# A graph layer with mixture of experts: graph weight applied to the gathered sums, Gram matrix, norms and router woven into the gather stage

## The chip, the core and the metric

The kernel runs on one core of one Trainium2 chip. The metric is the device time of one execution in microseconds; compared are medians of several executions. One execution is recorded by the profiler, and all rows below come from it.

## What is computed

One layer on 3125 nodes with 256 features and 53125 directed edges (self loops among them), the edges sorted by destination. The reference, cut to its core:

```python
xn = _layernorm(x)
# graph branch: GCNConv, then norm and relu
dinv = rsqrt(degree)                       # degree: edges that end in a node
h = xn @ W.T
out = segment_sum(dinv[src] * dinv[dst] * h[src], dst) + b
g = relu(layer_norm(out, gamma, beta))
# mixer branch: attention over features, per head
q, k, v = split(xn @ w_qkv + b_qkv)
attn = softmax(scale * k.T @ v)            # 64 x 64 per head
m = xn + attn applied to q
m = m + gelu(layernorm(m) @ w_fc1 + b_fc1) @ w_fc2 + b_fc2
x = x + g + m
# mixture of experts: 8 experts 256 -> 1024 -> 256, the two likeliest per node
xt = layernorm(x); top2 = top_k(softmax(xt @ Wr + br), 2)
x = x + sum over top2 of weight * expert(layernorm(xt))
```

The segment sum is linear, so the product with W may stand before it (on h) or behind it (on the sums).

## The kernel before

Nodes are 25 tiles of 128 rows (T). Edges are 52 groups of 1024 (G), each of eight gathers of 128 rows of 1 KB (GT). The program is written engine by engine: each of PE, DVE, ACT, POOL and SP has its own list of instructions, and semaphores tie them together. The order on an engine is the order in which the code is written, loops mostly rolled.

1. *Start* (0 to 44 us): SP loads edges, x and weights; DVE turns destinations into window offsets, takes the moments of x (L1166) and normalises it (L1135), five tiles at a time.
2. *Tile loop* (44 to 131): for each tile PE transposes x (L826), adds to the degree histogram with one-hot matrices that DVE makes (L1188 and L1190, L819), adds to the Gram matrix x^T x and the column sums (L832, L833), and multiplies x with the graph weight (L839). ACT copies x and h.
3. *Table* (131 to 147): the counts are copied (L1195), made into dinv, h is scaled with it (L1208 on DVE, L655 on ACT), SP stores it as the DRAM tensor `h_table` (L450), and POOL makes the first gather from it.
4. *Attention* (140 to 155) turns the Gram matrix into a 256 x 256 matrix by which every tile of x is then multiplied (the query step, L921).
5. *Gathers, first half* (172 to 502): two groups go with one query tile; 32 blocks of expert weights are loaded, cut into two 16-bit halves (DVE L1274, ACT) and stored again by SP.
6. *Gathers, mixer loop* (502 to 812, last add at 838): one tile of the mixer's hidden layer (L943, 36 matmuls, and L952, 18) goes with each group (L906).
7. *Norms and router* (839 to 914): for five chunks of five tiles DVE adds norm and relu of the graph branch to `xn` (L1417, L1420, L1423) and takes its moments (L1428); ACT and PE make the router's logits (copied at L728). Meanwhile SP loads the cut weights of the eight experts, 16 loads of 1 MB (L483), then stores `y_sum` and `x_rows` (L490, L492).
8. *Routing* (914 to 970): DVE ranks experts and finds each node's slot. L1518 stands behind a wait for the stored rows. POOL gathers expert rows, PE transposes them.
9. *Experts and output* (970 to 1382): 56 windows of 128 rows (L1033, L1045), then the output copy.

In stages 5 and 6 a group passes through four engines. `window_hot` (DVE, L1253) makes one-hot matrices of the destinations for each half group; `gather` (POOL, L536) fills one of four ring slots of eight rows blocks; `group` (PE, L906) sums both halves into one PSUM bank, 16 matmuls; `add_window` (DVE) copies the indices of a later group into `idx_s` (L1264) and adds the sum to two tiles of the accumulator `acc` (L1266, L1267). POOL's gather of group g waits for the copied indices (`idx_ready`), for the ring slot and for the half sums (`halves_summed`), and in the middle of each group it signals the one before as landed (`groups_ready`). If a group's destinations span more than two tiles, a flag `wide_i` is read after the last gather and everything is done in another way; it isn't with this input.

`wall` is one large SBUF tensor. It holds the working buffers up to the end of the gathers and then the experts' weights, which is why these are loaded late.

## Time and profile before

| what | us |
|---|---|
| median of three runs (1388.98 to 1394.88) | 1390.32 |
| the profiled execution | 1383.99 |
| its span, first to last instruction | 1381.9 |
| PE busy in the span | 986.1 (71%) |
| DVE busy | 685.5 (50%) |
| ACT busy | 387.0 (28%) |
| POOL busy | 565.9 (41%) |

The time of an execution holds 2.1 us beside the span in the profiled one. PE, PEld, DVE, ACT, POOL and SP are TensorE's matmuls and its weight loads, VectorE, ScalarE, GpSimd and SyncE. A busy time counts what an engine executes, not what it waits for; L536 is line 536 of the program above. A row of the view by stretch has: start and end, length, busy us (and count) of PE, PEld, DVE, ACT and POOL, PEclk, the mean busy share of the DMA engines, and GB/s moved.

### The profile page before, as it was taken

To read this page: it belongs to the slowest core of one execution; us is meant where nothing else is said; L and a number is where in the kernel's file an instruction comes from. 1 tells how busy PE (TensorE), PEld (TensorE's weight loads), DVE (VectorE), ACT (ScalarE), POOL (GpSimd) and SP (SyncE) were. 2 spreads that over 40 slices of the span, in tenths; PEclk is the share of its full clock that TensorE was granted. 3 is DMA by queue.
4 is the path that set the end of the run, shared out by engine and by line. 5 is a ranking of instruction groups with operands and counts; after the bars stand their busy time and mean duration, and the time that the engine had idled before them with its cause. 6 is when DMAs were issued, how large, how long until landed. Compare 5 with 4: busy or idle time off the path is not lost.

```text
span 1381.9 us, 29456 instructions
## 1 busy us (share of the span) xinstructions
PE 986.1 (71%) x7711; PEld 786.1 (57%) x7712; DVE 685.5 (50%) x1722; ACT 387.0 (28%) x1018; POOL 565.9 (41%) x539
## 2 busy tenths in 40 slices
PE   0798436466466568787878781943899999899993
PEld 0686224344344456665666661842777777777773
DVE  5776324543343334344444437847555555555551
ACT  1233312220111112111121210620444444444441
POOL 0000567666676555565556530001233333434321
PEclk9999567778777788998899886555899999999997
DMA  8000447765565432322333226910233333323324
GB/s 217 8 0 27 146 137 265 231 214 180 160 190 165 143 99 83 91 87 84 87 87 91 83 59 266 353 61 15 47 58 57 53 57 58 58 51 58 58 47 116
DMA packets 91128, 150.30 MB, mean 109 GB/s; under 512 B 25158, under 2 KB 65181, under 8 KB 91038
## 3 DMA queue, kind: packets, MB, share of 16 engines
q0 software_dynamic: 30720, 69.24, 20.2%
q1 hardware_dynamic: 59776, 80.30, 18.0%
q10 hardware_dynamic: 606, 0.45, 0.2%
q8 instruction: 12, 0.20, 0.1%
q14 instruction: 14, 0.11, 0.0%
HBM read 115.87 MB, written 37.28 MB: 111 GB/s over the span
## 4 chain that ended last, share of the span: by engine, by line
PE 60%; issue 15%; DVE 11%; another core or an unknown queue 6%; DVEq 3%; DMA 1%; ACT 1%; SPq 1%; POOLq 0%; ACTq 0%; POOL 0%
PE bank L1033 14%; PE bank L1045 11%; PE bank L906 11%; PE bank L943 6%; PE bank L952 5%; PE bank L832 2%; PE bank L839 2%; PE bank L1001 2%; PE bank L1014 2%; DVE wall L1253 1%; PE bank L819 1%; PE bank L953 1%; DVEq L1265 1%; DMA wall<-in_L_ffn_W 1%
## 5 line engine op out<-in xcount | busy, mean ns | idle before, releaser
L536 POOL DMA_INDIRECT wall<-h_table,idx_s x416 | 415.5, 999 | 374.0 <-DVE idx_s L1264 130.5
L1033 PE MATMUL bank<-acc,wall 128*128 128x128 f16 x2688 | 340.7, 224 | 0.1
L1045 PE MATMUL bank<-wall,acc 128*128 x1344 | 321.9, 275 | 2.9 <-DVE acc L1601 2.2
L906 PE MATMUL bank<-wall 128*128 (+1 forms) x832 | 234.9, 441 | 81.3 <-DVE wall L1253 57.8
L906 PEld LDWEIGHTS bank<-wall 128*128 128x128 f32 x832 | 180.6, 223 | 129.9 <-issue 101.2
L1033 PEld LDWEIGHTS bank<-acc,wall 128*128 x2688 | 223.8, 98 | 45.4 <-issue 0.7
L580 POOL DMA_INDIRECT y_sum<-acc,dest_i x56 | 89.5, 1597 | 228.1 <-DVE acc L1610 195.7
L772 ACT ACTIVATE acc<-bank,acc 128x128 f32<-128x128 f32 x448 | 121.6, 382 | 180.3 <-PE bank L1033 177.0
L1045 PEld LDWEIGHTS bank<-wall,acc 128*128 128x128 f16 x1344 | 130.1, 97 | 7.9 <-issue 3.3
L573 POOL DMA_INDIRECT xn<-x_rows,take_i x56 | 59.1, 1056 | 178.7 <-DVE take_i L1572 163.2
L943 PE MATMUL bank<-wall 128*128 128x128 f16 x900 | 80.6, 248 | 56.0 <-issue 54.1
L943 PEld LDWEIGHTS bank<-wall 128*128 128x128 f16 x900 | 67.4, 113 | 69.1 <-issue 63.7
L1264 DVE COPY idx_s<-wall (+1 forms) x48 | 8.7, 182 | 185.7 <-remote 128.9
L711 ACT ACTIVATE wall<-bank,vcol 128x128 f32<-128x128 f32 x150 | 41.4, 375 | 144.7 <-PE bank L943 114.3
L952 PE MATMUL bank<-wall 128*128 128x256 f16 x450 | 72.2, 323 | 2.4 <-issue 2.0
L1601 DVE TENSOR_TENSOR acc<-acc 128x1024 f16<-128x1024 f32 x56 | 68.4, 1221 | 8.4 <-ACT acc L777 8.4
L1253 DVE TENSOR_TENSOR wall<-wall,iota_f 128x512 f32<-128x512 f32 x104 | 67.0, 684 | 2.0 <-PE bank L906 2.0
L777 ACT ACTIVATE acc<-acc 128x1024 f16<-128x1024 f32 x56 | 59.2, 1057 | 12.9 <-ACT acc L772 12.8
L952 PEld LDWEIGHTS bank<-wall 128*128 128x128 f16 x450 | 51.3, 115 | 19.9 <-issue 4.2
L693 ACT ACTIVATE wall<-bank 128x256 f32<-128x256 f32 x25 | 9.6, 383 | 186.2 <-remote 165.7
L1608 DVE COPY dest_i<-slot_dest 128x1 int32 (+1 forms) x56 | 8.6, 154 | 94.8 <-PE bank L1045 79.4
L721 ACT ACTIVATE wall<-wall 128x768 f16<-128x768 f32 x24 | 20.2, 843 | 121.4 <-remote 109.6
(306 smaller groups left out, 1235.0 us busy)
## 6 DMA issues: line engine op xcount, KB each, us to landing
wall<-in_L_ffn_W SPq DMA_DIRECT2D x32, 512.0 KB
w_pair<-wall SPq DMA_DIRECT2D x32, 512.0 KB
wall<-w_pair SPq DMA_DIRECT2D x16, 1024.0 KB, 18.5
acc<-in_L_ffn_b SPq DMA_DIRECT2D x56, 128.0 KB
wall<-h_table,idx_s POOLq DMA_INDIRECT x416
h_table<-acc SPq DMA_DIRECT2D x5, 640.0 KB, 6.0
y_sum<-xn SPq DMA_DIRECT2D x5, 640.0 KB, 8.5
x_rows<-acc SPq DMA_DIRECT2D x5, 640.0 KB, 4.2
```

The source lines that it names most:

```text
L536: g.indirect_dma_start(ring[:, slot * GT + j, :], None, table, bass.IndirectOffsetOnAxis(ap=idx_s[:, slot, j:j + 1].bitcast(U32), axis=0)) ...
L573: g.indirect_dma_start(xe[a], None, x3rows, bass.IndirectOffsetOnAxis(ap=take_i[:, a:a + 1].bitcast(U32), axis=0)).then_inc(xe_in[a], 16)
L580: g.indirect_dma_start(ysum, bass.IndirectOffsetOnAxis(ap=dest_i[:, a:a + 1].bitcast(U32), axis=0), ys[a], None, compute_op=ALU.add).then_ ...
L772: ins = s.activation(h_f[a][:, m * P:(m + 1) * P], bank[2 * a + m // 4][:, m % 4 * P:(m % 4 + 1) * P], ACT.Gelu, bias=bcol[:, m:m + 1], sc ...
L777: s.activation(h_pair[a][0], h_f[a], ACT.Copy).then_inc(hidden_hi, 1)
L906: ins = mm(bank[0][:, 0:D], hot[h][:, j, :], ring[:, g % SLOTS * GT + (h * half + j), :], start=(h == 0 and j == 0), stop=(h == 1 and j == ...
L943: ins = mm(bank[2 + m // 4][:, m % 4 * P:(m % 4 + 1) * P], fc1_pair[:, k, m * P:(m + 1) * P, wh], hnT[xh][:, k * P:(k + 1) * P], start=(n ...
L952: mm(bank[5][:, 0:D], h1[xh][:, m * P:(m + 1) * P], fc2_pair[:, m, :, wh], start=(m == 0 and wh == 0 and xh == 0), stop=False)
L1033: ins = mm(bank[2 * a + m // 4][:, m % 4 * P:(m % 4 + 1) * P], pairs[:, e, k, wh, m * P:(m + 1) * P], xeT[a][xh][:, k * P:(k + 1) * P], st ...
L1045: ins = mm(bank[4 + a][:, 0:D], h_pair[a][xh][:, m * P:(m + 1) * P], pairs[:, e, K + m * D // BLK, wh, m * D % BLK:m * D % BLK + D], start ...
L1253: v.tensor_tensor(hot[h], lo_f[:, g, h * (GT // 2):(h + 1) * (GT // 2)].unsqueeze(2).to_broadcast([P, GT // 2, P]), iota_f[:, :].unsqueeze ...
L1601: v.tensor_tensor(h_pair[a][1], h_f[a], h_pair[a][0], ALU.subtract).then_inc(hidden_lo, 1)
```

## The change

- **Table.** The table holds the normalised x times dinv, without the graph weight; no product stands before the gathers. The weight is applied by `turn` to pairs of finished tiles of `acc`: PE transposes them, ACT copies, PE multiplies, DVE adds the bias. The dictionary TURNED names the group behind which each pair stands.
- **Histogram.** It comes first. Its one-hots are made two groups at a time, with the 16 edges as the innermost, contiguous direction (L1210, L1211), and the moments of x, their scales and the edge windows stand between them on DVE. ACT normalises x (`normal1`).
- **Gram matrix.** Ten tiles stand before the gathers on PE, five behind each of groups 0, 1 and 2. The attention chain stands at groups 3 to 6, the queries, two a group, at 7 to 19, the mixer from group 20 on.
- **Norms and router.** `normed` (DVE, ACT) and `route` (PE, ACT) take six chunks of 5, 5, 5, 5, 3 and 2 tiles behind groups 25, 33, 39, 47, 50 and 52, and one group later (NORMED, ROUTED).
- **POOL.** Gathers take their offsets from `src_i` itself; `idx_s`, L1264 and `groups_ready` are gone, PE waits for the landed rows itself. The flag is read before the first gather, and also covers whether tiles are finished when TURNED takes them (LIMITS; they are, with this input).
- **Experts.** All 16 loads stand in SP's list when the last `turn` is done, ahead of the last chunk's stores; those of the earlier chunks stand before.
- The loops over groups and tiles are written out.

```diff
+    TURNED = {16: (0, 1), 17: (2, 3), 18: (4, 5), 19: (6, 7), 32: (8, 9), 36: (10, 11), 37: (12, 13), 38: (14,),
+              45: (15, 16), 46: (17, 18), 47: (19,), 50: (20, 21, 22), 52: (23, 24)}
+    LIMITS = ((16, 6), (19, 8), (32, 10), (36, 15), (45, 20), (50, 23))
+    NORMED = {25: 0, 33: 1, 39: 2, 47: 3, 50: 4, 52: 5}
+    ROUTED = {26: 0, 34: 1, 40: 2, 48: 3, 51: 4, 53: 5}
...
+                if g_ == G:
+                    sp.wait_ge(turned, len(PAIRS))
+                    sp.wait_ge(groups_added, G)
+                    sp.wait_ge(mix_added, T)
+                    for e in range(E):
+                        load_pairs(e)
+                if g_ in NORMED:
+                    store_rows(NORMED[g_])
             sp.dma_start(ysum[T * P:T * P + P, :], xn[:, 0, :]).then_inc(base_stored, 16)
 
...
-            def gather(g_, slot, turn_before):
-
-                held(pool, passed, halves_summed, 2 * g_ + 2)
-                held(pool, passed, idx_ready, g_ + 1)
-                for j in range(GT):
-                    g.indirect_dma_start(ring[:, slot * GT + j, :], None, table,
-                                         bass.IndirectOffsetOnAxis(ap=idx_s[:, slot, j:j + 1].bitcast(U32), axis=0)).then_inc(gathered[slot], 16)
-                    if j == GT // 2 - 1 and turn_before is not None:
-                        held(pool, passed, gathered[slot - 1], turn_before * (16 * GT))
...
+            for g_ in range(G):
+                if g_ >= SLOTS:
+                    pool.wait_ge(halves_summed, 2 * (g_ - SLOTS) + 2)
+                for j in range(GT):
+                    e = g_ * GT + j
+                    g.indirect_dma_start(ring[:, g_ % SLOTS * GT + j, :], None, table,
+                                         bass.IndirectOffsetOnAxis(ap=src_i[:, e:e + 1].bitcast(U32), axis=0)).then_inc(gathered[g_ % SLOTS], 16)
...
+            def normal1(c):
+
+                act.wait_ge(scale1_ready, c + 1)
+                for t in range(c * CHUNK, (c + 1) * CHUNK):
+                    ins = s.activation(xn[:, t, :], xn[:, t, :], ACT.Identity, bias=bias1[:, t:t + 1], scale=rstd[:, t:t + 1])
+                ins.then_inc(ln1_done, 1)
...
+            def gram_tile(t):
+                if t % CHUNK == 0:
+                    pe.wait_ge(ln1_done, t // CHUNK + 1)
                 for k in range(K):
...
-                histogram(t)
-                for k in range(K):
-                    mm(bank[0][:, k * D:(k + 1) * D], xs[a][:, k * P:(k + 1) * P], xs[a], start=False, stop=False, skip_group_check=True)
-                    ins = mm(bank[1][:, k:k + 1], xs[a][:, k * P:(k + 1) * P], ones[:, 0:1], start=False, stop=False, skip_group_check=True)
-                ins.then_inc(xs_used, 1)
-                held(pe, passed, xT_ready, t + 1)
...
+            def group(g_):
+
+                pe.wait_ge(gathered[g_ % SLOTS], (g_ // SLOTS + 1) * (16 * GT))
+                if g_ > 1:
+                    pe.wait_ge(groups_added, g_ - 1)
+                half = GT // 2
+                for h in range(2):
+                    pe.wait_ge(hot_ready, 2 * g_ + h + 1)
+                    for j in range(half):
+                        ins = mm(bank[g_ % 2][:, 0:D], hot[h][:, j, :], ring[:, g_ % SLOTS * GT + (h * half + j), :],
+                                 start=(h == 0 and j == 0), stop=(h == 1 and j == half - 1))
+                    ins.then_inc(halves_summed, 1)
+
...
+            def turn(g_):
+
+                pe.wait_ge(groups_added, min(g_, G))
+                pe.wait_ge(wT_ok, 2)
+                routed_so_far = sum(at < g_ for at in ROUTED)
+                if routed_so_far:
+                    pe.wait_ge(lg_ready, routed_so_far)
+                for p, tiles in pairs_at(g_):
+                    for u, t in enumerate(tiles):
+                        for k in range(K):
+                            ins = t_.transpose(bank[6][:, u * D + k * P:u * D + (k + 1) * P], acc[:, t, k * P:(k + 1) * P], ident[:, :])
+                    ins.then_inc(accT_ps, 1)
+                    pe.wait_ge(accT_ready, p + 1)
+                    if p:
+                        pe.wait_ge(turned, p)
+                    for u, t in enumerate(tiles):
+                        for k in range(K):
+                            ins = mm(bank[7][:, u * D:u * D + D], accT_s[:, u * D + k * P:u * D + (k + 1) * P], gWT[:, k, :],
+                                     start=(k == 0), stop=(k == K - 1))
+                    ins.then_inc(turned_ps, 1)
...
+            for g_ in range(END):
+                for t in queries_at(g_):
+                    query_transposes(t)
+                if g_ < G:
+                    group(g_)
+                for t in grams_at(g_):
+                    gram_tile(t)
+                attention(g_)
+                for t in queries_at(g_):
+                    query(t)
+                if g_ == M0:
+                    pe.wait_ge(fc_split, NFC)
+                    pe.wait_ge(fc_bias, 1)
+                    mixer_up(0)
+                    mixer_inner(0)
+                    mixer_up(1)
+                t = g_ - M0 - 1
+                if 0 <= t < T:
+                    if t + 1 < T:
+                        mixer_inner(t + 1)
+                    if t + 2 < T:
+                        mixer_up(t + 2)
+                    mixer_down(t)
+                if g_ in TURNED:
+                    turn(g_)
+                if g_ in ROUTED:
+                    route(g_)
...
-            v.tensor_copy(counts_s[:, :], bank[1][0:HALF, HAT:HAT + HCOLS]).then_inc(counts_copied, 1)
+            step(v.tensor_copy(hi_b, tmp_i))
+            for b in range(G // 2):
+                if b > 1:
+                    dve.wait_ge(onehot_used, b - 1)
+                cols = slice(b * PAIR, (b + 1) * PAIR)
+                v.tensor_tensor(hot_lo[b % 2], lo_b[:, cols].unsqueeze(1).to_broadcast([P, HALF, PAIR]), iota_j, ALU.is_equal)
+                v.tensor_tensor(hot_hi[b % 2], hi_b[:, cols].unsqueeze(1).to_broadcast([P, HCOLS, PAIR]), iota_j[:, 0:HCOLS, :],
+                                ALU.is_equal).then_inc(onehot_made, 1)
+                if b % 4 == 3 and b // 4 < NC:
+                    first_statistics(b // 4)
+                if b % 4 == 1 and 0 < b // 4 <= NC:
+                    first_scales(b // 4 - 1)
+                if b == G // 2 - 4:
+                    edge_windows()
...
-                v.tensor_tensor(acc[:, a, :], acc[:, a, :], dinv[:, a].unsqueeze(2).to_broadcast([P, CHUNK, D]),
+                v.tensor_tensor(acc[:, a, :], xn[:, a, :], dinv[:, a].unsqueeze(2).to_broadcast([P, CHUNK, D]),
                                 ALU.mult).then_inc(table_ready, 1)
...
+            def turn(p, tiles):
+
+                dve.wait_ge(turned_ps, p + 1)
+                for u, t in enumerate(tiles):
+                    ins = v.scalar_tensor_tensor(acc[:, t, :], gb_b[:, :], deg_root[:, t:t + 1], bank[7][:, u * D:u * D + D],
+                                                 ALU.mult, ALU.add)
+                ins.then_inc(turned, 1)
...
+            for g_ in range(END):
+                if g_ < G:
+                    add_window(g_)
+                if g_ < G - 1:
+                    for h in range(2):
+                        window_hot(g_ + 1, h)
...
+                for p, tiles in pairs_at(g_):
+                    turn(p, tiles)
+                if g_ in NORMED:
+                    normed(NORMED[g_])
```

POOL around the gathers, in the order of its program. Before:

```order
L525 ISA gall<-gm 128x104
L536 DMA wall<-h_table,idx_s 128x256 x8
L544 UNCONDITIONAL_BRANCH
L544 ISA
L29 REGISTER_ALU
```

and behind the loop, L553 being the load of the flag:

```order
L536 DMA wall<-h_table,idx_s 128x256 x24
L553 TENSOR_LOAD wide_i
L553 ISA x2
L554 COMPARE_AND_BRANCH
L556 DMA acc<-h_table 128x25x256
```

Now:

```order
L567 ISA gall<-gm 128x104
L572 TENSOR_LOAD wide_i
L572 ISA x2
L573 COMPARE_AND_BRANCH
L575 UNCONDITIONAL_BRANCH
L575 ISA
L577 ISA
L577 COPY idx_s<-wall 128x8
L29 REGISTER_ALU
L580 DMA wall<-h_table,idx_s 128x256 x8
...
L589 DMA wall<-h_table,wall 128x256 x416
```

The flag's load and its branch moved from behind the gathers to ahead of them, and the 416 gathers stand in one row.

SP after the gathers, loads of weights (`wall<-w_pair`) and stores of rows. Before:

```order
L474 DMA xtile<-in_x 53x256
L483 DMA wall<-w_pair 128x2x2048 x16
L490 DMA y_sum<-xn 128x5x256
L492 DMA x_rows<-acc 128x5x256
L490 DMA y_sum<-xn 128x5x256
```

Now:

```order
L503 DMA y_sum<-xn 128x3x256
L505 DMA x_rows<-acc 128x3x256
L490 DMA wall<-w_pair 128x2x2048 x16
L503 DMA y_sum<-xn 128x2x256
L505 DMA x_rows<-acc 128x2x256
L535 DMA y_sum<-xn 128x256
```

Five chunks of stores moved ahead of the weights; the last one and the spare row block still stand behind them.

PE near the end of the gathers (L906 before and L873 now are group sums; L952 before and L962 now are the mixer's second product). Before, the last groups:

```order
L952 MATMUL bank<-wall 128x256 x18
L953 MATMUL bank<-wall,ones 128x256
L906 MATMUL bank<-wall 128x256 x8
L952 MATMUL bank<-wall 128x256 x18
L953 MATMUL bank<-wall,ones 128x256
L906 MATMUL bank<-wall 128x256 x16
```

Now groups 45 to 48:

```order
L963 MATMUL bank<-wall,ones 128x256
L975 MATMUL bank<-ident,acc 128x128 x4
L982 MATMUL bank<-wall 128x256 x4
L873 MATMUL bank<-wall 128x256 x8
L975 MATMUL bank<-ident,acc 128x128 x4
L982 MATMUL bank<-wall 128x256 x4
L873 MATMUL bank<-wall 128x256 x8
L975 MATMUL bank<-ident,acc 128x128 x2
L982 MATMUL bank<-wall 128x256 x2
L873 MATMUL bank<-wall 128x256 x8
L1000 MATMUL bank<-ident,x2s 128x128 x10
```

The turns (L975, L982) and the router's transposes (L1000) came in between the group sums; the mixer ends at group 45 where it ended beside group 50.

## Rows read from the trace of the kernel before

**Rows 1.** Busy time of the engines by stretch (columns as told above).

```profile
172.00:502.00 330.00, 186.91 (x642) 137.65 (x641) 126.31 (x246) 51.97 (x85) 215.26 (x212) 0.76 0.58 184
502.00:812.00 310.00, 245.62 (x1710) 190.02 (x1709) 129.07 (x297) 57.20 (x161) 180.80 (x184) 0.88 0.30 87
...
839.00:914.00 75.00, 47.45 (x200) 45.14 (x200) 55.22 (x183) 31.77 (x82) 0.00 (x0) 0.51 0.83 314
...
970.00:1382.00 412.00, 365.22 (x4139) 305.67 (x4136) 213.74 (x608) 190.33 (x560) 143.88 (x107) 0.97 0.31 59
```

**Rows 2.** Gathers by line (busy us, mean ns, idle), by tile (ns min/median/max).

```profile
L536 POOL DMA_INDIRECT wall<-h_table,idx_s x416 | 415.5, 999 | 374.0 <-DVE idx_s L1264 130.5 <-DMA h_table<-acc 124.5 <-issue 118.7
...
L536 POOL DMA_INDIRECT wall<-h_table,idx_s x416: 940/946/1943, 146.6 to 810.7; - x139
```

**Rows 3.** Timeline of one mixer iteration: start, duration, engine, operation, idle before.

```profile
574.37 0.94 POOL L536 DMA_INDIRECT wall<-h_table,idx_s  x1 [3.33 <-DVE idx_s L1264]
...
575.62 0.94 POOL L536 DMA_INDIRECT wall<-h_table,idx_s  x1 [0.30 <-issue]
...
579.07 3.72 PE L906 MATMUL bank<-wall 128*128 x16
...
583.19 0.95 POOL L536 DMA_INDIRECT wall<-h_table,idx_s  x1 [0.30 <-issue]
...
586.70 0.17 DVE L1264 COPY idx_s<-wall  x1 [1.17 <-remote]
...
587.66 0.94 POOL L536 DMA_INDIRECT wall<-h_table,idx_s  x1 [3.52 <-DVE idx_s L1264]
```

**Rows 4.** Groups by line and shape: count, busy us, mean ns, idle before.

```profile
L1188 DVE TENSOR_TENSOR wall<-wall,iota_b 128x512 bf16<-128x512 bf16 x52 | 35.8, 688 | 24.7 <-PE bank L819 24.7
L832 PE MATMUL bank<-wall 128*128 128x256 f32 x100 | 33.9, 426 | 0.0
L1190 DVE TENSOR_TENSOR wall<-wall,iota_b 128x400 bf16<-128x400 bf16 x52 | 29.5, 568 | 0.0
L921 PE MATMUL bank<-wall 128*128 128x256 f32 x100 | 28.8, 414 | 24.2 <-issue 15.6 <-ACT wall L693 8.6
...
L833 PE MATMUL bank<-ones,wall 128*128 128x1 f32 x100 | 13.9, 208 | 0.0
```

**Rows 5.** Timeline: edge arithmetic at the start, and counts to the first gather.

```profile
15.22 0.18 DVE L1143 COPY idx_s<-wall 128x32 int32<-128x32 int32 x1 [4.83 <-DMA wall<-in_src]
...
18.34 0.59 DVE L1153 TENSOR_TENSOR wall<-wall 128x416 f32<-128x416 f32 x1
...
131.19 0.20 DVE L1195 COPY counts_s<-bank 64x50 f32<-64x50 f32 x1 [2.67 <-PE bank L855]
...
146.62 1.30 POOL L536 DMA_INDIRECT wall<-h_table,idx_s  x1 [124.52 <-DMA h_table<-acc]
```

**Rows 6.** Timeline of DVE: the last add, and one chunk of norms.

```profile
838.07 0.48 DVE L1267 SCALAR_TENSOR_TENSOR acc<-bank,mlo,acc 128x256 f32 x1
...
850.35 2.07 DVE L1417 SCALAR_TENSOR_TENSOR acc<-acc,mean,gg_b 128x256 f32<-128x256 f32 x5
852.45 2.07 DVE L1420 SCALAR_TENSOR_TENSOR acc<-acc,rstd,gbe_b 128x256 f32<-128x256 f32 x5
854.55 1.49 DVE L1423 SCALAR_TENSOR_TENSOR xn<-acc,xn 128x1280 f32<-128x1280 f32 x1
856.08 1.73 DVE L1428 BATCH_NORM_STATS2 st<-xn 128x6 f32<-128x256 f32 x5
```

**Rows 7.** Timeline from the weights' loads to the first expert matmul.

```profile
839.63 24.75 SPq L483 DMA_DIRECT2D wall<-w_pair  x16
...
913.86 0.36 DVE L1472 TENSOR_REDUCE r<-lg 128x25 f32<-128x200 f32 x1 [12.80 <-ACT lg L728]
...
928.39 0.37 DVE L1518 TENSOR_TENSOR m<-m,gbe_b 128x200 f32<-128x200 f32 x1
...
969.64 2.63 PE L1033 MATMUL bank<-acc,wall 128*128 128x128 f16 x23
```

1194 lines of the change are left out of this document (556 added, 638 removed).

## The prediction

> **What bounds the kernel now.** I read the busy time by stretch first [rows 1]. Experts and output (970 to 1382) keep PE at 365 of 412 us and the change does not touch them. From 172 to 812 no engine is full: PE 187 of 330, then 246 of 310; POOL 215, then 181. From 839 to 914 PE runs at a granted clock of 0.51, the lower level (1.2 GHz), with the DMA engines 83% busy at 314 GB/s. Next the costliest groups and the tile view [rows 2]: POOL issues 416 gathers and sat idle 374 us before them: 130.5 for the index copy L1264, 124.5 for the table. The median gather takes 0.946 us, the mean 999 ns. One iteration of the mixer loop [rows 3] is the pace of the gather stage: the gathers start at 574.37 and 575.62, so 1.25 apart and 10.0 for eight; the last starts at 583.19; DVE copies indices at 586.70; the next burst starts at 587.66. The period is 13.3 us, 10.0 of issue and 3.3 of waiting. PE's group sum was recorded from 579.07 to 582.79, yet DVE moved only at 586.70: 3.9 us in which no engine shows why. Gathers set the floor, 52 x 10.0 = 520 us; a round trip POOL, landing, PE, DVE sets the period.
>
> Four pieces tile the span of 1381.9: first gather at 146.6 [rows 5]; gather stage to the last add at 838.07 + 0.48 = 838.6 [rows 6], that is 692; from there to the first expert matmul at 969.64, 131 [rows 7]; and 412.3 to the end. The profiled execution took 1383.99, 2.1 over its span; the median of the runs, 1390.3, is 8.4 over it. I add 8.4.
>
> **1. Up to the first gather (before: 146.6).** The loop over tiles (x transposes, x times weight, copies) goes; a histogram comes first. L839 and its transposes are no longer made; Gram and column sums (L832, L833: 33.9 + 13.9 us over 25 tiles, 1.9 a tile [rows 4]) run for ten tiles before the gathers, beside DVE, and for 15 behind. DVE is what ends last: 26 one-hot steps of 1024 + 800 elements. The rows for 512 and 400 elements, 688 and 568 ns [rows 4], differ by 1.07 ns an element, so 1.95 us a step, 2.04 with a gap at each: 53 us. Their innermost walk is a broadcast; the new one is contiguous, and at half the time it is 28. No row shows which. Beside them on DVE: 25 statistics at 1.73 / 5 [rows 6] with 35 small operations at 0.2 [rows 5], of which most overlap, 12 us; scales 2.3; ten passes for the windows at the 0.59 of L1153 or less [rows 5], 4.4; limits, 12 small operations, 2.5. That is 21. Before, the first edge operation stood at 15.22, released by the second edge array [rows 5]; with dst alone and first I let it go 4.6 earlier, an estimate, and four passes of 0.4 put the one-hots at 12.2. So the counts are there at 61 to 86 and, as from 131.19 to 146.62 [rows 5], 15.4 later the first gather, plus 1.3 for the flag's load and waits now ahead of it on POOL: 78 to 104. Normalising moves to ACT (25 x 0.6) and is hidden under DVE. I take the middle, 92, since the nearest rows show the full price but for another walk: **-55**.
>
> The Trainium skill, VectorE: DVE Perf Modes, section "Mode 2x_1P", says that a tensor-tensor operation makes two results a cycle if data are 16 bits wide, step one and aligned to 4 bytes. The new layout fits and the old one did not; by it the first gather comes at 78, by the rows' rate at 104; the trace shows the single rate alone.
>
> **2. The gather stage (before: 692).** Removed: 40 waits for the index copy, 130.5 us in all, though the wait for the ring slot stays. POOL may run four groups ahead. Added on the stage's engines: 15 Gram tiles x 1.9 = 29; the attention chain, 16; 13 pairs of `turn` inside it. A pair is four transposes 1.0, a copy 0.8 and four products of 256 columns at 28.8 / 50 = 0.58 by L921 [rows 4], less overlap, 3.8 on PE: 49. Routing of five chunks, about 6 each with a wait for ACT's normalised rows: 28. `normed` on DVE, a chunk of five: 1.7 statistics + 2.07 + 2.07 + 1.49 + 1.73 [rows 6] and some 25 small operations at 0.2 with three trips to ACT for a root, 14; the next group's sum cannot be added until it ends, and what the ring covers of it is about 8: 28 for five chunks. The statistics stop at group 20, 15. Sum 165. Cover: PE was idle 143 + 64 = 207 us in these stretches [rows 1], and POOL's removed waits 130.
>
> By stretch: groups 0 to 2 with five Gram tiles each (3.7 + 9.6, PE sets the pace) 40; groups 3 to 6, attention's in-order hand-overs, 44; 7 to 19 with two queries each, 9.2 us of PE and the turns at 16 to 19, 10.6 x 13 + 10 = 148; group 20, 26; 25 mixer groups at 12.1 (PE busy alone 246 / 23.5 = 10.4 a period, the old period 13.2) 303, plus three chunks at 25, 33, 39 that exceed the ring by 8 to 9, plus five turns 19: 347; 46 to 51, six groups, two chunks and four pairs, 84; the last sum's landing and adds, 6. **695, +3.** Low end 640: mixer groups at 10.8 and the chunks hidden by the ring. High end 780: the mixer keeps 13.2 (+27), chunks and routes uncovered (+35), stretches of gathers and dearer hand-overs (+23).
>
> What is queued behind the added waits: behind PE's wait for `accT_ready`, `x2_ready` and `lg_ready` stand the next group's sum and the next inner product; behind DVE's for a root from ACT stand add and one-hots of the next group, for which POOL's ring waits.
>
> **3. Last add to first expert matmul (before: 131).** Only the last turn (4.6), a chunk of two tiles (9.5) and its route (4) are left of the old 75 us: logits 19 after the last add. The next 14.5, routing up to the point where DVE waits for the stored rows (913.86 to 928.39 [rows 7]), are unchanged: +33. But the 16 loads of 1 MB stand ahead of the last rows' stores on SP's queue. They start at +4.6. The stretch from 839 moved 314 GB/s at a busy share of 0.83 [rows 1], so 378 while busy: 16.8 MB take 44 us by that, 53 by the mean. I take 44, since nothing interrupts them, and the stores end at about +52. Then the 41.2 from 928.39 to 969.64 [rows 7]: **+93, so -38**; without the queueing +74 (33 + 41.2), with loads at 314 GB/s +101; the range goes from 80 to 101.
>
> **4. Experts and output** 412: 0.
>
> **Sum.** 92 + 695 + 93 + 412 = 1292, + 8.4 = **1300**. Ends: 78 + 640 + 80 + 412 = 1210, 104 + 780 + 101 + 412 = 1397, both with all terms at one end.
>
> **Rivals.** (A) *POOL sets the pace.* With four slots and no copy, everything added fits PE's and DVE's gaps: 27 groups at 10.0, mixer groups at 10.4, and 90 for Gram, group 20 and chunks: 620. Span 92 + 620 + 93 + 412 = 1217, 1225 with the overhead. For it: 207 us of PE idle. Against: engines take their orders in sequence, and PE at 10.4 has no room for 3.8. (B) *The change does not do what it says*: the wait is not the copy's. PE's sum was recorded done 3.9 us before DVE saw it, 3.5 after the last gather began [rows 3]. If a sum is only seen when a burst of gathers ends, the copy's removal frees nothing; periods stay at 13.2 and 12.6 and the additions come partly on top: stage 755, time 1360. (C) *Slower*: in-order waits. PE stands behind `turn`, `route` and each hand-over while POOL drains its ring, and nothing of the 165 is absorbed: 692 + 165 = 857, span 1454, time 1462. For it: DVE's additions wait on ACT and PE at each step; against: the ring is 40 us deep and one chunk takes 14. It decides from a stage of 692 + 55 + 38 = 785 on, where the gains of parts 1 and 3 are used up.
>
> **Chances.** Forecast 0.55, A 0.2, B 0.14, C 0.11. Under 0.5% no change can be told by a measurement of this kernel; that is 1383 to 1397. Faster 0.84: forecast, A, and most of B. Same 0.05: B with a dearer start and tail. Slower 0.11: C. The 80% range is 1225 to 1385: from A's time to B's with the dearer start, which leaves C and the half of A that lies below.
>
> **What would show each step.** First gather at 78 if one-hot rows of 1024 elements last about 0.6, at 104 if 1.1 to 1.2. POOL's gathers in groups 7 to 19 run without waits in steps of 1.25 if the ring covers; idle time before them ends on PE's sums, not on a copy; 13.2 between bursts in the mixer is B. The last add stands at 787. After it: logits at +19, loads until about +50, and DVE waiting some 18 us for the stored rows before the window positions; without that wait part 3 is 18 too dear. I am wrong at large if PE's rows in the mixer groups grow beyond 12.1 a group without a `turn` in them, or if the first chunk at group 25 opens a gap in POOL's gathers of over 15 us.

## The result, and the profile after

Over ten executions each, the changed kernel takes 1415.27 us (1409.40 to 1422.29) against 1390.46 us before: a ratio of 1.0183, 95% interval 1.0151 to 1.0214. It is slower; the forecast was 1300, range 1225 to 1385. The profiled execution took 1406.91 us, with a span of 1405.0.

The stretches of the profile after, cut at the places that answer to those of [rows 1]: to the first gather, groups 0 to 20, groups 21 to 45, the last six groups, the tail, experts and output. The columns are as there.

```profile
0.00:92.00 92.00, 69.16 (x507) 66.25 (x508) 62.85 (x189) 23.90 (x49) 2.46 (x12) 1.00 0.46 124
92.00:402.00 310.00, 196.87 (x750) 145.55 (x750) 107.14 (x187) 52.84 (x75) 194.29 (x193) 0.76 0.57 183
402.00:816.00 414.00, 293.45 (x1992) 237.71 (x1992) 183.06 (x450) 94.98 (x239) 192.92 (x201) 0.81 0.28 83
816.00:894.00 78.00, 49.40 (x210) 39.09 (x210) 39.15 (x119) 13.23 (x31) 24.50 (x24) 0.79 0.21 63
894.00:993.00 99.00, 27.11 (x108) 19.61 (x107) 51.54 (x143) 7.32 (x18) 4.72 (x5) 0.52 0.49 189
993.00:1405.00 412.00, 365.34 (x4140) 305.93 (x4138) 213.69 (x609) 190.72 (x560) 144.91 (x107) 0.97 0.31 59
```

Three of the four pieces came out near the forecast. The gather stage did not:

| piece of the span | before | forecast | after |
|---|---|---|---|
| start to first gather | 146.6 | 92 | 91.9 |
| first gather to last add | 692 | 695 | 802 |
| last add to first expert matmul | 131 | 93 | 99 |
| from there to the end | 412 | 412 | 412 |
| span | 1382 | 1292 | 1405 |

So the change saves 55 us at the front and 32 behind the gathers, and pays 110 in between. The gathers, by line as in [rows 2]:

```profile
L589 POOL DMA_INDIRECT wall<-h_table,wall x416 | 411.8, 990 | 369.5 <-PE bank L873 185.7 <-issue 138.7 <-remote 45.0
```

The 130 us of waits for the index copy are gone, and in their place stand 186 us of waits for PE's group sums (L873) and 45 whose source the profile can't name. Inside the stage POOL is idle longer than before: of the old 374.0 us, 124.5 lay ahead of the first gather, of the new 369.5 only 24.3, so 345 us stand where 250 stood. Where the stage's 802 us lie is seen from the starts of the add of each group (L1293, before L1266). Forecast by stretch and measured:

| groups | forecast | after |
|---|---|---|
| 0 to 2 | 40 | 70 |
| 3 to 6 | 44 | 60 |
| 7 to 19 | 148 | 161 |
| 20 | 26 | 19 |
| 21 to 45 (mixer) | 347 | 414 |
| 46 to 51 and the last add | 90 | 78 |

In the mixer a group without norms, router or turn takes 12.8 and 11.1 us in turn, 12.0 in the mean (forecast 12.1, before 13.2). What fills the rest is seen at the first chunk of norms. Timeline of groups 26 and 27:

```profile
471.37 3.72 PE L873 MATMUL bank<-wall 128*128 128x256 f32 x16
...
479.50 1.73 DVE L1391 BATCH_NORM_STATS2 st<-acc 128x6 f32<-128x256 f32 x5
...
492.89 0.19 DVE L1425 RECIPROCAL scale<-std_b 128x5 f32<-128x5 f32 x1 [0.27 <-ACT std_b L732]
493.49 2.08 PE L1000 MATMUL bank<-ident,x2s 128*128 128x128 f32 x8 [11.02 <-ACT x2s L737]
494.31 0.48 DVE L1293 SCALAR_TENSOR_TENSOR acc<-bank,mhi,acc 128x256 f32 x1 [1.23 <-issue]
...
501.84 0.69 PE L1000 MATMUL bank<-ident,x2s 128*128 128x128 f32 x2 [6.28 <-ACT x2T L751]
...
503.01 1.02 PE L1006 MATMUL bank<-wr_s,x2T 128*128 128x8 f32 x4 [0.47 <-ACT x2T L751]
...
510.37 5.19 PE L873 MATMUL bank<-wall 128*128 128x256 f32 x16
...
516.33 0.48 DVE L1293 SCALAR_TENSOR_TENSOR acc<-bank,mhi,acc 128x256 f32 x1 [14.04 <-PE bank L873]
```

PE sums group 26 from 471.4. DVE is in `normed` from 479.5 to 493.1 and adds the sum only at 494.3. PE stands before the router's transposes (L1000) for 11.0 us and then before ACT's copy for 6.3, since ACT first scales the rows (L743, 2.1), loads a table (1.3) and does a mixer tile (L713 and L719, 2.5); the router's small products (L1006 and L1007, five tiles at 1.47) take 7.4 more; and only at 510.4 comes the sum of group 27, 39 us after that of 26. The two groups took 27.7 and 22.0 instead of 24 together: **25.7 us for one chunk**. The chunks at groups 33 and 39 cost the same (27.7 and 22.5, 27.7 and 22.7); the two in the last six groups cost less, by experiment 1 some 26 together.

A `turn` waits too, but not for the same reason. Rows of group 37:

```profile
681.08 0.66 PE L975 MATMUL bank<-ident,acc 128*128 128x128 f32 x4
...
685.27 0.94 POOL L589 DMA_INDIRECT wall<-h_table,wall  x1 [0.30 <-issue]
688.11 0.42 DVE L1370 SCALAR_TENSOR_TENSOR xn<-bank,xn 128x256 f32<-128x256 f32 x1 [5.36 <-remote]
688.16 0.84 ACT L719 ACTIVATE wall<-wall 128x768 f16<-128x768 f32 x1 [5.64 <-remote]
...
689.55 3.78 PE L982 MATMUL bank<-wall 128*128 128x256 f32 x8 [7.81 <-ACT wall L723]
```

The transposes are recorded done at 681.7. ACT has a mixer tile ahead of the copy, but stands idle for 5.6 us before that tile's last step (L719). The semaphore events of the trace (when each signal is raised) show why: PE's signal for its product L963, recorded done at 681.15, is raised at 688.08, and the signal for the transposes at 688.14. Both come 1.9 us after POOL has issued the last gather of its burst (686.2), which landed at 687.75. So PE's results reach the other engines late here, by 6 to 7 us. (The profile models the ends of matmuls; either they ended late or their signals came late.) Groups 37, 38 and 39 take 18.3, 21.1 and 19.8.

This is no single case. From 20 us into the gathers on, of 184 signals that PE gives while POOL issues, 124 come more than 1 us behind the recorded end, 4.1 us in the mean; of 64 that it gives while POOL stands still, 4 do. In the kernel before it is 108 of 162, 5.0 in the mean, and 1 of 30.

A third loss has no counterpart in the sum. Group 0 is added at 110.4, group 1 at 150.7. PE in between, beside POOL:

```profile
125.85 0.59 PE L873 MATMUL bank<-wall 128*128 128x256 f32 x1 [0.83 <-issue]
...
127.25 0.78 PE L873 MATMUL bank<-wall 128*128 128x256 f32 x1 [0.82 <-issue]
...
129.38 0.59 PE L873 MATMUL bank<-wall 128*128 128x256 f32 x1 [1.34 <-issue]
...
131.49 0.59 PE L873 MATMUL bank<-wall 128*128 128x256 f32 x1 [1.53 <-issue]
...
142.17 0.95 POOL L589 DMA_INDIRECT wall<-h_table,wall  x1 [0.31 <-issue]
150.22 0.94 POOL L589 DMA_INDIRECT wall<-h_table,wall  x1 [7.09 <-PE bank L873]
```

PE issues one instruction at a time, with starts 1.4, 2.1 or 2.8 us apart, multiples of 0.7, and nothing that it waits for. The stretch begins at 115, while POOL issues 40 gathers without a break from 91.9 to 143.1, and ends 3 us behind them. Everything in that sum had its operands: the rows of group 1 had landed by 114.

### The profile page after: what moved, and what is told of

Read it like the earlier page. It is cut to its first block, busy times and chain, and to the rows that moved or that the text cites. A ratio compares the mean times of both kernels' runs of the same rounds, so it can differ in the third digit from the quotient of the medians.

```text
span 1405.0 us, 25528 instructions
## 1 busy us (share of the span) xinstructions
PE 1001.3 (71%) x7703; PEld 814.1 (58%) x7704; DVE 657.4 (47%) x1693; ACT 383.0 (27%) x971; POOL 563.8 (40%) x539
## 4 chain that ended last, share of the span: by engine, by line
PE 55%; DVE 12%; issue 11%; another core or an unknown queue 9%; ACT 6%; DMA 3%; SPq 2%; POOL 1%; DVEq 0%; POOLq 0%; ACTq 0%
PE bank L1066 13%; PE bank L873 11%; PE bank L1078 10%; PE bank L952 4%; SPq L490 2%; PE bank L931 2%; PE bank L820 2%; PE bank L962 2%; PE bank L1047 2%; PE bank L1006 2%; ACT wall L713 1%; PE bank L982 1%; PE bank L932 1%; PE bank L841 1%
## 5 line engine op out<-in xcount | busy, mean ns | idle before, releaser
L589 POOL DMA_INDIRECT wall<-h_table,wall x416 | 411.8, 990 | 369.5 <-PE bank L873 185.7
L873 PE MATMUL bank<-wall 128*128 128x256 f32 x832 | 221.4, 422 | 38.9 <-issue 18.1
L873 PEld LDWEIGHTS bank<-wall 128*128 128x128 f32 x832 | 174.7, 215 | 77.4 <-issue 38.7
L1293 DVE SCALAR_TENSOR_TENSOR acc<-bank,mhi,acc 128x256 f32 x52 | 25.1, 483 | 260.1 <-PE bank L873 218.1
L952 PE MATMUL bank<-wall 128*128 128x128 f16 x900 | 76.7, 247 | 33.9 <-issue 32.2
L952 PEld LDWEIGHTS bank<-wall 128*128 128x128 f16 x900 | 65.8, 113 | 47.2 <-issue 42.5
L713 ACT ACTIVATE wall<-bank,vcol 128x128 f32<-128x128 f32 x150 | 41.6, 376 | 128.7 <-remote 99.0
L671 ACT ACTIVATE wall<-wall 128x1024 f16<-128x1024 f32 x32 | 33.6, 1054 | 157.3 <-DMA wall<-in_L_ffn_W 109.9
L1000 PE MATMUL bank<-ident,x2s 128*128 128x128 f32 x50 | 13.7, 438 | 80.5 <-ACT x2s L737 59.3
L982 PE MATMUL bank<-wall 128*128 128x256 f32 x100 | 34.8, 504 | 43.9 <-issue 23.4
L1370 DVE SCALAR_TENSOR_TENSOR xn<-bank,xn 128x256 f32<-128x256 f32 x25 | 10.6, 424 | 112.0 <-remote 109.4
L962 PE MATMUL bank<-wall 128*128 128x256 f16 x450 | 58.5, 285 | 4.8 <-DVE wall L1366 4.8
```

Of the source, the lines that this page charges most:

```text
L589: g.indirect_dma_start(ring[:, g_ % SLOTS * GT + j, :], None, table, bass.IndirectOffsetOnAxis(ap=src_i[:, e:e + 1].bitcast(U32), axis=0)) ...
L873: ins = mm(bank[g_ % 2][:, 0:D], hot[h][:, j, :], ring[:, g_ % SLOTS * GT + (h * half + j), :], start=(h == 0 and j == 0), stop=(h == 1 an ...
L952: ins = mm(bank[2 + m // 4][:, m % 4 * P:(m % 4 + 1) * P], fc1_pair[:, k, m * P:(m + 1) * P, wh], hnT[xh][:, k * P:(k + 1) * P], start=(n ...
L962: mm(bank[5][:, 0:D], h1[xh][:, m * P:(m + 1) * P], fc2_pair[:, m, :, wh], start=(m == 0 and wh == 0 and xh == 0), stop=False)
```

## The experiments

Each ratio is against the kernel before on the same chip; medians of different chips differ by up to 1.4%, so ratios are compared. The changed kernel stands at 1.0183. Two theories at first: **S**, hand-overs in sequence (an engine stands before another's result while the next group's sum or add is queued behind it), and **R**, PE held back while POOL issues.

**1. Norms and router behind the gathers.**

```diff
-    NORMED = {25: 0, 33: 1, 39: 2, 47: 3, 50: 4, 52: 5}
-    ROUTED = {26: 0, 34: 1, 40: 2, 48: 3, 51: 4, 53: 5}
+    NORMED = {52: 0, 53: 1, 54: 2, 55: 3, 56: 4, 57: 5}
+    ROUTED = {52: 0, 53: 1, 54: 2, 55: 3, 56: 4, 57: 5}
```

> The changed kernel with norms and router of all six chunks behind the last group. Theory S (hand-overs in sequence: DVE holds the next group's add for a whole chunk, 14 us, and PE holds the next group's sum for the router, so a chunk costs the gather stage about 26 us and the ring hides none of it): the stage from first gather to last add falls from 802 to about 680, the tail from last add to first expert matmul grows from 99 to about 160; time about 1350 against 1415. Theory R (the stage is long since PE is starved while POOL issues gathers, whatever the norms do): the stage stays within 15 of 802 and the tail's growth comes on top, about 1470.

Measured: 1393.18 us, ratio 1.0003 (0.9970 to 1.0036). The gather stage fell from 802 to 705 (expected 680), and groups 21 to 45 from 414 to 337: 77 for three chunks, the 25.7 each that the timeline showed. The last six groups fell by 26 for two chunks, and groups 0 to 20 took 6 more. The tail grew by 83, not 61: one behind the other, chunks of five end 22.3 apart. So weaving the norms in gives back what it saves: 97 in the stage against 83 in the tail. R, which had the stage at 802, falls for the chunks, and S holds, though the time is 3% above the 1350 expected: 25 us in the stage and 22 in the tail.

**2. The router alone two groups later.**

```diff
-    ROUTED = {26: 0, 34: 1, 40: 2, 48: 3, 51: 4, 53: 5}
+    ROUTED = {28: 0, 36: 1, 42: 2, 49: 3, 51: 4, 53: 5}
```

> The changed kernel with the router's part of chunks 0 to 3 two groups later than now (groups 28, 36, 42, 49), norms where they are. Theory S with the cost split: PE no longer waits for ACT's normalised rows, about 10 us a chunk; DVE's 14 us and the router's 7.4 us of matmuls stay: about 1375. Theory R: within 10 of 1415.

Measured: 1409.00, ratio 1.0115 (1.0081 to 1.0149), a gain of 0.7% where 2.8% was expected; the profiled execution doesn't show it (its stage took 808 instead of 802). Its timeline around the first router chunk:

```profile
507.88 3.72 PE L873 MATMUL bank<-wall 128*128 128x256 f32 x16
...
528.37 2.49 PE L1000 MATMUL bank<-ident,x2s 128*128 128x128 f32 x10
...
531.33 1.02 PE L1006 MATMUL bank<-wr_s,x2T 128*128 128x8 f32 x4 [0.47 <-ACT x2T L751]
...
538.70 5.50 PE L873 MATMUL bank<-wall 128*128 128x256 f32 x16
```

Group 29 took 30.5 with the rows long normalised. DVE's hold (27.7 for group 26) and the router's part no longer overlap, so both are paid in full, 15.7 and 18.5 over 12; the two groups between them, at 8.0 and 10.6, catch up 5 of it. What I had put down to the wait for the rows was mostly hidden under DVE's hold.

**3. Norms in three parts.** Each chunk's work is cut at two of its three waits for a root, the parts stand behind three groups in a row, the router one group later.

```diff
+    NSTEP = {25: [(0, 0)], 26: [(0, 1)], 27: [(0, 2)], 33: [(1, 0)], 34: [(1, 1)], 35: [(1, 2)], 39: [(2, 0)], 40: [(2, 1)], 41: [(2, 2)], 47: [(3, 0)], 48: [(3, 1)], 49: [(3, 2)], 50: [(4, 0)], 51: [(4, 1)], 52: [(4, 2)], 53: [(5, 0), (5, 1), (5, 2)]}
+    ROUTED = {28: 0, 36: 1, 42: 2, 50: 3, 52: 4, 53: 5}
...
-                if g_ in NORMED:
-                    normed(NORMED[g_])
+                for c, part in NSTEP.get(g_, ()):
+                    normed(c, part)
```

> The changed kernel with each chunk of norms cut in three parts that stand behind three groups in a row, and the router one group after the last part. No work is added or taken. Theory S: a chunk's pieces of 3 to 8 us fit beside PE's 10 us a group, the excess of a chunk falls from 26 us to about 10, so about 1340. Theory R: within 10 of 1415.

Measured: 1387.63, ratio 0.9966 (0.9940 to 0.9992), 2.1% off, where 5% was expected. Groups 26 to 29 take 18.7, 13.6, 9.6 and 25.3: 19 over four normal ones instead of 26. Direction right, size under half: the router's 13 stays.

**4. Stores ahead of the weight loads.**

```diff
-                    for e in range(E):
-                        load_pairs(e)
                 if g_ in NORMED:
                     store_rows(NORMED[g_])
             sp.dma_start(ysum[T * P:T * P + P, :], xn[:, 0, :]).then_inc(base_stored, 16)
+            for e in range(E):
+                load_pairs(e)
```

> The changed kernel with the 16 weight loads behind the last chunk's stores on SP's queue. If the queueing is what the 16.7 us wait of DVE for the stored rows is, it goes, and the first expert matmul comes 14 to 17 us earlier: about 1400. If the loads, now some 13 us later, end after the routing, the first experts wait for weights instead: 1410 to 1420.

Measured: 1397.86, ratio 1.0012 (0.9970 to 1.0054). From the last add to the first expert matmul it is 82.0 instead of 98.6. The changed kernel had

```profile
906.91 27.44 SPq L490 DMA_DIRECT2D wall<-w_pair  x16
...
951.90 0.37 DVE L1523 TENSOR_TENSOR m<-m,gbe_b 128x200 f32<-128x200 f32 x1 [16.65 <-DMA y_sum<-xn]
...
992.79 1.46 PE L1066 MATMUL bank<-acc,wall 128*128 128x128 f16 x12
```

and the 16.65 us are gone, at no price, though the loads start 16 us later (923.0 instead of 906.9). The queueing of which part 3 of the prediction speaks is shown.

**5. A pause on POOL: waiting for the landing.**

```diff
                 for j in range(GT):
...
+                pool.wait_ge(gathered[g_ % SLOTS], (g_ // SLOTS + 1) * (16 * GT))
```

> The changed kernel; POOL waits after each group of eight gathers until they have landed, so no burst is longer than 10 us (the first one is 51 us in the changed kernel, and from 114 to 146 us PE's instructions then stand 0.7 us apart and more). If an unbroken burst of gathers holds PE back, the 40 us between the adds of groups 0 and 1 fall to about 14, the rest stays (POOL has 10 + 2 us a group, PE needs 12): about 1392. If PE's slow stretch has another cause, the 40 us stay and the pauses cost some us: 1415 to 1425.

Measured: 1358.19, ratio 0.9758 (0.9709 to 0.9806). A wait more, and 4.2% less time, over twice what was expected. Groups 0 and 1 are 10.0 apart, not 40; and groups 28 to 32 of the mixer, 12.2 in the mean, fall to 9.6. So PE was held back in the mixer's bursts too. Its own rows show it: the 36 products of a mixer tile (L952) last 2.2 us where nothing holds them up; the median is 4.5 in the changed kernel, 5.7 in the kernel before (L943 there), 2.2 here.

**6. POOL two groups ahead at most.**

```diff
-                if g_ >= SLOTS:
-                    pool.wait_ge(halves_summed, 2 * (g_ - SLOTS) + 2)
+                if g_ >= AHEAD_G:
+                    pool.wait_ge(halves_summed, 2 * (g_ - AHEAD_G) + 2)
```

with AHEAD_G = 2.

> The changed kernel with POOL at most two groups ahead of PE's sums instead of four. Same question from the other side: the first burst ends after three groups, at 123 us instead of 143. If the burst holds PE back, group 1 is added at about 130 instead of 151; in the mixer the shallower ring exposes landing and hand-over, so a group takes 13 us instead of 12: total 1405 to 1425. If the burst does nothing, group 1 stays at 151.

Measured: 1394.71, ratio 1.0012 (0.9983 to 1.0041). Group 1 comes 20.6 behind group 0; the mixer keeps 12.0 a group. A shallower ring costs nothing here (it gains 1.7% over the changed kernel's 1.0183, and in the profile the 20 us between groups 0 and 1 are all of it), so the depth beyond two groups that I counted on as a cover covered nothing.

**7. The kernel before without index copies.** POOL's loop is written out and reads `src_i`; DVE's copy goes.

```diff
-                    v.tensor_copy(idx_s[:, g % SLOTS, :], src_i[:, bass.ds((g + SLOTS) * GT, GT)]).then_inc(idx_ready, 1)
...
-                                         bass.IndirectOffsetOnAxis(ap=idx_s[:, slot, j:j + 1].bitcast(U32), axis=0)).then_inc(gathered[slot], 16)
+                                         bass.IndirectOffsetOnAxis(ap=src_i[:, e:e + 1].bitcast(U32), axis=0)).then_inc(gathered[g_ % SLOTS], 16)
```

> The kernel before with the gathers reading the edge indices where they lie, so that DVE's copies of them and POOL's waits for these copies are gone (130 us of POOL's idle time in the trace before); PE still hears of landed groups through POOL. If the copy sets the pace of a group, the period in the mixer loop falls from 13.2 to about 12 us and the kernel takes about 1355. If the copy only is the last to arrive and PE's sum the real pace, within 5 us of before.

Measured: 1341.02, ratio 0.9622 (0.9584 to 0.9659). Its timeline, to be held against [rows 3]:

```profile
609.32 0.95 POOL L545 DMA_INDIRECT wall<-h_table,wall  x1 [0.30 <-issue]
...
611.60 2.33 PE L944 MATMUL bank<-wall 128*128 128x128 f16 x28 [0.50 <-issue]
611.75 0.84 ACT L722 ACTIVATE wall<-wall 128x768 f16<-128x768 f32 x1 [7.08 <-remote]
611.89 0.42 DVE L1332 SCALAR_TENSOR_TENSOR xn<-bank,xn 128x256 f32 x1 [5.26 <-remote]
612.08 0.94 POOL L545 DMA_INDIRECT wall<-h_table,wall  x1 [1.82 <-remote]
...
617.87 3.72 PE L907 MATMUL bank<-wall 128*128 x16
...
624.34 0.94 POOL L545 DMA_INDIRECT wall<-h_table,wall  x1 [1.88 <-DMA wall<-h_table,wall]
```

The period is 12.3 instead of 13.2 us: POOL now waits 1.8 between bursts, not 3.3. The copy was the last link of what sets the pace. This one part of the change, alone, is worth 50 us (the edit also writes POOL's loop out; no run shows what that does alone). The rest of the wait is PE's signal. The burst's last gather is issued by 610.3; the signals of the sum before, recorded done at 609.2, are raised at 611.7 and 611.8, and ACT, DVE and POOL all start by 612.1. In the kernel before, the sum recorded done at 582.8 is signalled at 586.0, 1.9 us after the burst's last gather, and copy and wake-up add 1.6 more.

**8. Hand-overs spread.** On top of 3 and 4, a turn's transposes stand behind one group and its products behind the next, and the router's two transposing steps and its products behind three groups (chunks 0 to 2). `turn` is cut in two, and PE's loop reads:

```diff
                 if g_ < G:
                     group(g_)
...
+                if g_ in LATE and LATE[g_] != g_:
+                    turn(LATE[g_])
...
                 if g_ in TURNED:
-                    turn(g_)
-                if g_ in ROUTED:
-                    route(g_)
+                    turn_first(g_)
+                    if g_ in LATE and LATE[g_] == g_:
+                        turn(g_)
+                for c, part in RSTEP.get(g_, ()):
+                    route(g_, c, part)
```

> The changed kernel with the norms cut in three parts, stores ahead of the loads, and each hand-over of turn and router to ACT spread over groups: transposes behind one group, the products that need ACT's copy behind the next. Theory S (in-order waits for hand-overs): a turn costs 4 instead of 8 us in seven groups and a router chunk 9 instead of 16 in three, on top of -27 and -17 measured for the two other parts: about 1330. If the work itself and not the waits fills PE: about 1370.

Measured: 1330.38, ratio 0.9553 (0.9508 to 0.9599). The same work in another order, 6.2% less time than the changed kernel. Expected were 1330. The stage takes 717, the tail 101: the 17 us that experiment 4 took out of the tail are used up by routers that now stand behind the last add, and the stage gained that much more than was forecast, so the exact hit is in part luck. It is the waits and not the work that fill PE. Beyond what experiments 3 and 4 gained alone, the spread hand-overs are worth some 2.5%; how much of it is ACT's queue and how much the late signals of PE, whose cost a later product no longer pays, isn't separated.

**9. A pause that waits for nothing.**

```diff
+                for i in range(7):
+                    g.memset(idx_s[:, :], 0).then_inc(idle_done, 1)
+                    pool.wait_ge(idle_done, 7 * g_ + i + 1)
```

> The changed kernel; behind each group of eight gathers POOL does seven tiny memsets, each waited for (about 2 us in all), without any wait for the gathers' landing. The wait for the landing brought the changed kernel from 1415 to 1358. If it is the unbroken issue by POOL that holds the other engines back, this pause does the same: 1355 to 1375. If it is that gathers are still under way (only a wait for their landing empties the queue), it stays near 1400 or above.

Measured: 1337.15, ratio 0.9569 (0.9531 to 0.9607), better than the wait for the landing. So no wait for the landing is needed, and bursts of gathers without a break are what costs. The expectation took this outcome for proof that it is the issue and not the gathers under way. It isn't, for the pause is about as long as the landing. By the trace's DMA packets, the last rows of a group land 1.5 us after its last gather is issued; the pause between two groups is 1.4 us in the first three and mostly 1.7 from then on, so the last rows land within 0.1 us of the next gather's start in the first three, and mostly 0.2 before it later. PE's signals become late less often, too: 96 of 206 instead of 124 of 184. The same 32 us of both kernels, first the changed one, then this one:

```profile
114.00:146.00 32.00, 8.70 (x21) 5.09 (x20) 0.78 (x1) 2.11 (x2) 22.42 (x23) 0.55 0.52 164
```

```profile
114.00:146.00 32.00, 26.56 (x143) 23.14 (x141) 10.61 (x16) 5.28 (x5) 24.41 (x36) 1.00 0.80 268
```

PE executes 143 matmul records instead of 21, its granted clock is at the upper level instead of 0.55, DVE does 10.6 us of work instead of 0.8, and the data moved rise from 164 to 268 GB/s. POOL gives up 1.1 us of every 11.

**10. Both together**, 8 with 5, and 8 with 9, and 8 with three memsets in place of seven (same diffs).

> The version with norms in three parts, stores first and hand-overs over two groups (1330), with POOL's wait for the landing of each group added. If the two gains add: 1330 - 57, less what both had taken from the same turns (some 25 us): about 1295. If the pauses only shorten what the spreading has already hidden: 1320.

> The version with spread norms, turns and router (1330), with seven tiny memsets on POOL behind each group in place of the wait for landing (which gave 1296). On the changed kernel this pause gave 1337 where the wait for landing gave 1358. If both causes are separate: 1275 to 1290. If what the shorter pause won is the same as what spreading won: about 1296.

> The version with spread norms, turns and router and short pauses (0.908 of before), with three tiny memsets on POOL behind each group instead of seven, so some 0.5 us of pause instead of 1.1. If any break in POOL's issue is enough: the same or 10 to 20 us less, 0.90 of before. If the pause must be long enough to work something off: back towards the version without pauses, 0.93 to 0.955.

Measured: with the wait for landing 1295.82, ratio 0.9280 (0.9245 to 0.9315); with seven memsets 1254.15, ratio **0.9081** (0.9021 to 0.9140); with three 1301.45, ratio 0.9420 (0.9365 to 0.9475). The gathers' row with seven, and with three:

```profile
L597 POOL DMA_INDIRECT wall<-h_table,wall x416 | 425.7, 1023 | 179.0 <-issue 154.2 <-POOL idx_s L600 15.3 <-PE bank L887 8.0
```

```profile
L597 POOL DMA_INDIRECT wall<-h_table,wall x416 | 427.7, 1028 | 264.3 <-issue 151.5 <-PE bank L887 90.6 <-remote 18.4
```

With seven, the waits for PE have fallen from 186 us in the changed kernel to 8 us and the stage takes 646: gathers set the pace at last. The two gains add up for the most part (0.9553 and 0.9569 apart, 0.9081 together, 0.894 if nothing were shared), and a pause must be long enough: three memsets give under a third of the gain that seven do. With three, the next gather mostly starts 0.4 us before the last rows have landed, with seven 0.2 after. That fits gathers under way as the cause; no run tells the length of the pause from the landing.

**11. Pauses in the kernel before**, on top of 7.

> The kernel before without index copies (1341), with POOL's wait for the landing of each group added. Its mixer period is 12.2 us, POOL's burst 10. If bursts hold the other engines back here too, the period falls by 0.5 to 1: about 1315 to 1330. If its many waits had already cut the bursts, the added 2 us put POOL on the path: 1341 to 1360.

> The kernel before without index copies (0.962 of before), with seven tiny memsets on POOL behind each group. The wait for landing in this place cost it 1.4%. If pauses help wherever POOL issues without a break: the period of the mixer loop falls from 12.2 us towards 11.5, 0.94 to 0.955. If PE's sum and the landing are its pace: 0.962 to 0.975.

Measured: 1364.65, ratio 0.9759 (0.9717 to 0.9802), and 1347.70, ratio 0.9780 (0.9726 to 0.9834), both worse than 0.9622. In that kernel POOL stops 1.8 us before each burst anyhow, for PE's signal. With the added pauses the mixer's period is 12.5 and 12.4 us instead of 12.3; in the profile with memsets one group (27) takes 31.3 us, for a cause that stays open. Pauses are no gain by themselves.

**12. One single pause** in the first burst.

```diff
+                if g_ == 2:
+                    for i in range(7):
+                        g.memset(idx_s[:, :], 0).then_inc(idle_done, 1)
+                        pool.wait_ge(idle_done, i + 1)
```

> The changed kernel with one single pause of seven tiny memsets (about 1.3 us) on POOL, behind the third group of gathers, at about 122 us, in the middle of PE's slow stretch. If a gap in the burst is what PE's stretch waits for, the page of instructions that now comes at 143.2 comes at about 123, group 1 is added at about 128 instead of 151, and the whole takes 15 to 22 us less, about 1395; the rest of the trace stays. If the length of the burst as a whole counts, group 1 stays at 145 or later.

Measured: 1402.27, ratio 1.0142 (1.0074 to 1.0210), not told apart from 1.0183, and group 1 comes 38.0 behind group 0. The trace also bears on another suspicion, that PE's own instructions come late behind the gathers on the DMA engines: the one 16 KB packet of instructions in the stretch, taken for PE's, started at 143.2 in the changed kernel and at 134.2 here, and PE went on in multiples of 0.7 us until 147.

```profile
114.00:146.00 32.00, 11.97 (x32) 6.90 (x31) 1.22 (x2) 2.11 (x2) 22.48 (x30) 0.58 0.53 163
```

A late packet of instructions doesn't explain the stretch, and one gap at 122 does not end a stretch that has begun at 117, while in experiment 9, with gaps at 102 and 113, it doesn't begin. But the two gaps differ in more than their place: here rows of the third group were landing all through the pause, and the last landed at 124.9, 1.1 us after the next gather had started. So this run, too, leaves open whether a break in the issue or the end of the landings is what counts.

## Why the prediction was wrong

**Part 1, to the first gather: the number right, its reason not.** 92 forecast, 91.9 measured. I left open whether the new one-hots run at the old rate or at twice it, and took the middle (its terms add up to 103 at the upper end, not 104, so the middle is 91). They run at twice: 1024 elements take what 512 took in [rows 4].

```profile
L820 PE MATMUL bank<-wall 128*64 128x50 bf16 x416 | 51.5, 300 | 10.6 <-DVE wall L1211 10.6
...
L1210 DVE TENSOR_TENSOR wall<-wall 128x1024 bf16<-128x1024 bf16 x26 | 17.9, 688 | 10.3 <-PE bank L820 10.3
L1211 DVE TENSOR_TENSOR wall<-wall 128x800 bf16<-128x800 bf16 x26 | 14.9, 574 | 0.0
```

That agrees with what the prediction cites of the Trainium skill, VectorE: DVE Perf Modes, section "Mode 2x_1P", and by that rule alone the gather would have come at 78. It came at 92 because the new layout is dear on the other side: the histogram's matmuls (L820) keep PE busy 51.5 us for 416, 0.124 each; before it was 18.0 by L819 (0.043 each). A step takes PE 2.0 us and DVE 1.3, so PE sets the pace wherever no other work stands between on DVE. Their operands are now 16 elements apart, which is the chief thing that differs in them; no run here changed that alone. From the counts (73.9) to the first gather it was 18.0, forecast 16.7.

**Part 2, the gather stage: 107 us off, and the step that failed.** "What the ring covers of it is about 8" and "routing of five chunks, about 6 each": a chunk of norms and router in the mixer costs 25.7 and not the 8 to 9 by which it was to exceed the ring. For the five chunks I had 28 us beside 28 of the router; they cost 97 together by experiment 1, of which 77 fall on the three in the mixer. Three things were wrong in it. The router's 6 us a chunk has no row behind it: 15 small products a chunk at 1.47 us a tile are 7.4 alone, at 361 ns each as in the kernel before. The waits for ACT were taken as ACT's own work, when ACT has rows to scale, a table to load and a mixer tile ahead; `turn` costs 6 to 9 instead of 3.8, since PE's signal to ACT comes late. And the ring was taken for a cover of DVE and PE. It covers POOL only: with two groups ahead instead of four the time did not get longer (experiment 6). PE, at 10.4 busy of 12, has no slack with which to make up 26 us. Three chunks, 52 us too dear together, and the turns make nearly all of the 67 us that groups 21 to 45 took too long.

How little was absorbed is seen from experiment 7. Without the copies the stage of the kernel before takes 648 (144.5 to 792.1); with everything woven in it takes 802. The additions cost some 155 of the 165 that I had listed.

The second part of the error, 30 us in groups 0 to 2, is PE's slow stretch. The sum holds nothing for it, though [rows 3] had shown a sign: a sum recorded done 3.9 us before DVE took it up, in the kernel before. I read that as time in which no engine shows why. DVE was in fact at three operations of a mixer tile from 583.31 to 585.53, and PE's signal came at 586.02. A third part are groups 3 to 6, 60 us instead of 44, and 7 to 19, 161 instead of 148. The pauses of experiment 9 don't shorten groups 3 to 6 (62), so the attention chain's hand-overs were priced too low; no run takes them apart.

The mixer's normal period came out as forecast (12.1, 12.0 measured), but with PE's products at twice their free length in it, of which the forecast knew nothing. Group 20 took 19 instead of 26, the last six groups 78 instead of 90.

**Part 3, the tail: right.** 93 forecast, 99 measured, of which 16.7 are the wait behind the loads. Six are the router of chunk 4, which stands ahead of the last turn, so that loads start at +12.7 and not at +4.6. **Part 4: right.**

**The rivals.** What happened is (C), at 0.11: in-order waits that nothing absorbs, its point of decision at a stage of 785, its full price 857, measured 802. I had its mechanism and its place, and argued it away with the ring's 40 us; that signals come late, which makes the waits longer, it doesn't say. The step from 692 + 165 to 695 needed 162 us to be absorbed; that PE was idle 207 us in those stretches was the reason, but idle time of an engine that waits in sequence is not room for more work in that sequence. (A), the gathers as the pace, is what spread_busy reached, with a stage of 646. (B) falls as a forecast: taking the index copy away was a gain of 3.8%. Its mechanism is what the traces show, though: in the kernel before, the signals of 29 of 52 sums come over 0.5 us late (4.2 in the mean), and in the mixer's steady groups 1.7 to 1.9 us after a burst of gathers has ended. The wrong step was from there to "frees nothing": the copy stood between the signal and POOL, and that much was saved.

The range was too narrow at the top: it left all of C out.

## What to carry to other kernels

When work is woven into a pipelined loop, price each hand-over by what is queued ahead of it on the engine that answers, and put the two halves of a hand-over behind different steps: here the same work in another order (norms cut, stores first, hand-overs spread) was worth 6% (0.9553 against 1.0183). Idle time of an engine counts as cover only if no wait stands in its sequence; a ring between two engines covers the one that fills it and no other. And where one engine issues indirect DMAs without a break, try a short pause behind each batch and look at the issue gaps of all the others. It helps only where the issuing engine doesn't stop by itself (experiment 11).
